# Loading and projecting Wk ahead of the folded weight product in an eight-core attention and FFN kernel

## What was changed

Wk is loaded first and cast by ScalarE (ACT), and all eight K blocks of PRE run before M; the first four accumulate tile by tile as Wk arrives. x chunks 2 and 3 get buffers of their own and load among Wk's tiles. WxT and Ww come next. Ww is loaded in column halves of 256 rows, so both halves of M's computation follow arriving tiles, on 8 banks instead of 7. The constants that the first transposes need (idn, gcol, bcol) are issued on ScalarE's queue, the others on SyncE's later. Wr, Wv and Wo follow; the broadcast loads of the scales (sc1, sc2) come after Wo instead of after Wv. POOL casts WxT, Wr, Wv and two tiles of Wo; DVE casts the other six in slot 0. PRE ends with two Z and four R blocks. Slot 0 takes two Z blocks and R blocks 4 to 7 (these from slot 1). Slot 0 has no dequantization: its three tiles are spread over slots 12 to 14.

The diff, without buffer and semaphore declarations:

```diff
-PRE = ([("Z", i) for i in range(2)] + [("K", i) for i in range(4)] + [("Z", i) for i in range(2, 4)]
-       + [("K", i) for i in range(4, 8)] + [("R", i) for i in range(4)])
+PRE = [("K", i) for i in range(8)] + [("Z", i) for i in range(2)] + [("R", i) for i in range(4)]
...
     p = s // 2 + 1
-    blks = [("V", 2 * s), ("V", 2 * s + 1)]
+    if s == 0:
+        blks = [("Z", 2), ("Z", 3), ("V", 0), ("V", 1), ("R", 6), ("R", 7)]
+    else:
+        blks = [("V", 2 * s), ("V", 2 * s + 1)]
...
         blks += [("Z", 2 * s + 2), ("Z", 2 * s + 3)]
-    if 0 < s and p < NCH // 2:
+    if 1 < s and p < NCH // 2:
...
     FILL[NCH - 1][3 + _i] = [("F", _i)]
+LEAD = [[("O", 2 * s - 2), ("O", 2 * s - 1)] if s else [("R", 4), ("R", 5)] for s in range(NCH)]
...
 for _s in range(NCH):
-    if _s:
-        ORDER += [("O", 2 * _s - 2), ("O", 2 * _s - 1)]
+    ORDER += LEAD[_s]
...
 XT = [[s + 4] if s + 4 < NCH else [] for s in range(NCH)]
-DQ = [list(range(3 * s, 3 * s + 3)) for s in range(NCH)]
+DQ_N = [0] + [3] * 11 + [4] * 3 + [3]
+DQ = [list(range(sum(DQ_N[:s]), sum(DQ_N[:s + 1]))) for s in range(NCH)]
...
+    def tx_bank(c):
+        return op.bitcast(BF16) if c in (1, 3) else tbb
...
+    def x_home(c):
+        if c in (2, 3):
+            return xq[c - 2], 1, d_xq[c - 2]
+        return xb[c % 2], (c // 2 if c >= 4 else 1), d_x[c % 2]
...
     def sync_prog(e):
         def x_load(c):
-            if c >= 2:
-                e.wait_ge(s_xn, c - 1)
-            e.dma_start(out=xb[c % 2][:, :],
-                        in_=x[L * c:L * (c + 1), :]).then_inc(d_x[c % 2], 16)
+            dst, _, done = x_home(c)
+            if c >= 4:
+                e.wait_ge(s_xn, 1 + (c - 4) if c < 6 else c - 1)
+            e.dma_start(out=dst[:, :], in_=x[L * c:L * (c + 1), :]).then_inc(done, 16)
...
+        def wk_load(n):
+            if n >= NRA:
+                e.wait_ge(s_ck, n - NRA + 1)
+            e.dma_start(out=wsa[n % NRA][:, :],
+                        in_=Wk[128 * n:128 * (n + 1), :]).then_inc(d_wa[n % NRA], 16)
...
+        def ww_load(n):
+            h, j = n // 4, n % 4
+            r = 8 + n
+            if r - NRA < 8:
+                e.wait_ge(s_ck, r - NRA + 1)
+            else:
+                e.wait_ge(s_cw, r - NRA - 7)
+            e.dma_start(out=wsa[r % NRA][:, :].rearrange("q (a f) -> q a f", a=2),
+                        in_=Ww[256 * j:256 * (j + 1), 512 * h:512 * (h + 1)].rearrange(
+                            "(a q) f -> q a f", q=128)).then_inc(d_wa[r % NRA], 16)
...
+        def wb_load(n):
+            if n >= NRB:
+                e.wait_ge(s_cp, n - NRB + 1)
+            src = (WxT, Wr, Wv, Wo)[n // 8]
+            e.dma_start(out=wsb[n % NRB][:, :],
+                        in_=src[128 * (n % 8):128 * (n % 8 + 1), :]).then_inc(d_wb[n % NRB], 16)
...
         x_load(1)
-        for dst, src in ((idn, c_ID), (gcol, gc), (bcol, bc), (cU, c_U), (msk, c_MSK),
-                         (g2col, g2c), (b2col, b2c), (b1col, b1c)):
-            e.dma_start(out=dst[:, :], in_=src).then_inc(d_const, 16)
+        for n in range(3):
+            wk_load(n)
+        x_load(2)
+        wk_load(3)
+        x_load(3)
+        for n in range(4, 8):
+            wk_load(n)
+        for j in range(4):
+            wb_load(2 * j)
+            ww_load(j)
+            wb_load(2 * j + 1)
...
                         in_=bw[None, 512 * h:512 * (h + 1)]).then_inc(d_bw, 16)
-        for n in range(16):
-            if n >= NRD:
-                e.wait_ge(s_cd, n - NRD + 1)
-            src = (WxT, Ww)[n % 2]
-            e.dma_start(out=wsd[n % NRD][:, :],
-                        in_=src[128 * (n // 2):128 * (n // 2 + 1), :]).then_inc(d_wd[n % NRD], 16)
-        x_load(2)
-        x_load(3)
-        for n in range(32):
-            if n >= NRP:
-                e.wait_ge(s_cp, n - NRP + 1)
-            src = (Wk, Wr, Wv, Wo)[n // 8]
-            e.dma_start(out=wsp[n % NRP][:, :],
-                        in_=src[128 * (n % 8):128 * (n % 8 + 1), :]).then_inc(d_wp[n % NRP], 16)
-            if n == 10:
-                x_load(4)
-            if n == 18:
-                x_load(5)
-            if n == 23:
-                e.wait_ge(d_scl, 32)
-                e.dma_start(out=sc1[:, :], in_=s1b_d.unsqueeze(1).broadcast_to(
-                    [8, 16, 4096])).then_inc(d_sc, 16)
-                e.dma_start(out=sc2[:, :], in_=s2b_d.unsqueeze(1).broadcast_to(
-                    [32, 4, D])).then_inc(d_sc, 16)
+        for n in range(4, 8):
+            ww_load(n)
+        for dst, src in ((cU, c_U), (msk, c_MSK), (g2col, g2c), (b2col, b2c), (b1col, b1c)):
+            e.dma_start(out=dst[:, :], in_=src).then_inc(d_const, 16)
+        for n in range(8, 16):
+            wb_load(n)
+        x_load(4)
+        for n in range(16, 24):
+            wb_load(n)
+        x_load(5)
+        for n in range(24, 32):
+            wb_load(n)
+        e.wait_ge(d_scl, 32)
+        e.dma_start(out=sc1[:, :], in_=s1b_d.unsqueeze(1).broadcast_to(
+            [8, 16, 4096])).then_inc(d_sc, 16)
+        e.dma_start(out=sc2[:, :], in_=s2b_d.unsqueeze(1).broadcast_to(
+            [32, 4, D])).then_inc(d_sc, 16)
...
             if s == 0:
-                e.wait_ge(s_cp, 32)
+                e.wait_ge(s_cp, 26)
+                e.wait_ge(s_co, 6)
...
                 w1_load(e, 2)
-            dq_store(e, DQ[s][0])
+            for t in DQ[s][:1]:
+                dq_store(e, t)
...
     def tensor_prog(e):
-        e.wait_ge(d_const, 128)
+        e.wait_ge(d_c0, 48)
...
         tensor_xT(e, 1)
+        e.wait_ge(s_xnf, 2)
         for k in range(KSL):
-            e.wait_ge(s_cd, 2 * k + 2)
-            for m in range(7):
-                ins = e.matmul(mbanks[m], wO[:, D * k + 128 * m:D * k + 128 * (m + 1)],
-                               wV[:, D * k:D * k + 512], start=(k == 0), stop=(k == KSL - 1),
-                               skip_group_check=True)
+            e.wait_ge(s_ck, k + 1)
+            for m in range(4):
+                for q in range(2):
+                    f0 = D * k + 128 * (2 * m + q)
+                    ins = e.matmul(pb[m][:, 256 * q:256 * (q + 1)], wK[:, f0:f0 + 128],
+                                   xn_fm[0][:, k, :], start=(k == 0 and q == 0),
+                                   stop=(k == KSL - 1), skip_group_check=True)
                 if k == KSL - 1:
-                    ins.then_inc(s_Mmm, 1)
-        for m in range(7, 16):
-            i, h = (7, 0) if m == 7 else (m - 8, 1)
-            e.wait_ge(s_Mev, m - 6)
+                    ins.then_inc(s_mm["K"], 1)
+            if k == 2:
+                tensor_xT(e, 2)
+        tensor_xT(e, 3)
+        for blk in PRE[4:8]:
+            tensor_block(e, blk)
+        def m_mul(h, m, k):
+            if k == 0:
+                if h:
+                    e.wait_ge(s_Mev, m + 1)
+                elif m == 2:
+                    e.wait_ge(s_xnf, 4)
+                elif m >= 4:
+                    e.wait_ge(s_k, m + 1)
+            ins = e.matmul(mbanks[m], wO[:, D * k + 128 * m:D * k + 128 * (m + 1)],
+                           wV[:, D * k + 512 * h:D * k + 512 * (h + 1)], start=(k == 0),
+                           stop=(k == KSL - 1), skip_group_check=True)
+            if k == KSL - 1:
+                ins.then_inc(s_Mmm, 1)
...
+        for h in range(2):
+            kb = (6, 4)[h]
             for k in range(KSL):
-                ins = e.matmul(mbanks[m % 7], wO[:, D * k + 128 * i:D * k + 128 * (i + 1)],
-                               wV[:, D * k + 512 * h:D * k + 512 * (h + 1)], start=(k == 0),
-                               stop=(k == KSL - 1), skip_group_check=True)
-            ins.then_inc(s_Mmm, 1)
-            if m == 11:
-                tensor_xT(e, 2)
-            if m == 14:
-                tensor_xT(e, 3)
+                if h == 0:
+                    e.wait_ge(s_cp, k + 1)
+                e.wait_ge(s_cw, 4 * h + k // 2 + 1)
+                if k < kb:
+                    for m in range(8):
+                        m_mul(h, m, k)
+            for m in range(8):
+                for k in range(kb, KSL):
+                    m_mul(h, m, k)
         e.wait_ge(s_Mev, 16)
-        for blk in PRE:
+        for blk in PRE[8:]:
...
     def tensor_xT(e, c):
         e.wait_ge(s_xn, c + 1)
-        if 0 < c < 5:
-            e.wait_ge(s_xnf, c)
+        if c >= 2:
+            e.wait_ge(s_xnf, c - 1 if c < 4 else c)
...
         for k in range(KSL):
-            ins = e.transpose(tbb[:, 128 * k:128 * (k + 1)], xn_tm[:, 128 * k:128 * (k + 1)],
+            ins = e.transpose(tx_bank(c)[:, 128 * k:128 * (k + 1)], xn_tm[:, 128 * k:128 * (k + 1)],
...
             if idx == 0:
-                e.wait_ge(s_cp, 32)
+                e.wait_ge(s_cp, 26)
+                e.wait_ge(s_co, 6)
...
             e.wait_ge(s_xnf, 2 * p + 2)
-            if idx == 0:
-                e.wait_ge(s_cp, 8 if kd == "K" else 16)
```

(109 more changed lines are left out.)

## The program it belongs to

```python
xn = (x - mu) / jnp.sqrt(var + EPS) * ln_g + ln_b      # x is layernormed once before this
w = jax.nn.sigmoid(xn @ Wx @ Ww + bw)
k = xn @ Wk;  v = xn @ Wv;  r = jax.nn.sigmoid(xn @ Wr)

def step(state, inp):
    kt, vt, wt, rt = inp
    state = (1.0 - wt)[..., None] * state + kt[..., None] * vt[..., None, :]
    return (state, jnp.einsum('bhd,bhde->bhe', rt, state))

y = outs @ Wo
x = x + _layernorm(attn(_layernorm(x)))
h = _layernorm(_layernorm(x)) * ln_gamma + ln_beta
z = silu(h @ dequant(fc1_q) + fc1_bias) @ dequant(fc2_q) + fc2_bias
x = x + _layernorm(_layernorm(x) + 0.5 * z)
```

## Baseline

| what | before |
|---|---|
| median of the runs | 952.94 us |
| the profiled execution: its time, its span | 953.08 us, 951.5 us |
| PE busy | 883.5 us (93%) |
| PE busy, windows 0-31, 31-62, 62-85 us | 10.33, 23.44, 22.93 us |
| first M matmul, first matmul of PRE | at 18.83, 62.06 us |
| first matmul of slot 0, slot 1, slot 2 | at 91.62, 126.80, 154.44 us |
| last Wv cast, first and last Wo cast on POOL, begin | at 85.08, 99.90, 109.72 us |
| ACT's R activations in PRE, Exp, Ln, Exp of each block | 0.60, 0.63, 0.63 us |

### Its profile

The page is one execution under the profiler, slowest core; times in us unless marked ns, Lnnn a source line. Parts: engine busy times, 40 slices in busy tenths (PEclk is TensorE's granted clock), DMA queues, the critical chain, the costliest instruction groups (busy, mean ns, idle before and its releaser), DMA issues.

```text
span 951.5 us, 18408 instructions; the slowest of 8 cores (943.8 to 951.5 us)
## 1 busy us (share of the span) xinstructions
PE 883.5 (93%) x6280; PEld 468.4 (49%) x6280; DVE 445.1 (47%) x868; ACT 367.1 (39%) x595; POOL 266.9 (28%) x309
## 2 busy tenths in 40 slices
PE   2688389999999999999889999999999999999996
PEld 1246146666666666665544444444444444444442
DVE  5330278888888888867674245200322003210123
ACT  0236137475757565665643311144012420044111
POOL 2164423333333333322220016210234003420041
PEclk9999679999999999999979999999999999999999
DMA  8999744555455554447978982130012201210011
GB/s 234 323 310 247 251 156 145 178 179 166 153 171 178 170 148 144 152 146 244 253 257 252 318 270 89 45 89 1 23 67 85 49 1 45 89 44 1 1 66 45
DMA packets 56535, 137.61 MB, mean 145 GB/s; under 512 B 21978, under 2 KB 22106, under 8 KB 55292
## 3 DMA queue, kind: packets, MB, share of 16 engines
q1 hardware_dynamic: 56380, 136.29, 46.0%
q0 software_dynamic: 64, 0.13, 0.1%
HBM read 102.98 MB, written 33.69 MB: 144 GB/s over the span
## 4 chain that ended last, share of the span: by engine, by line
PE 73%; DVE 9%; DMA 9%; issue 5%; POOL 1%; ACT 1%; SPq 1%; DVEq 0%; POOLq 0%; ACTq 0%
PE pb L715 23%; PE up L681 15%; PE op L681 7%; PE pb L547 7%; PE pb L518 6%; PE pb L532 6%; DMA wsp<-Wo 3%; DVE xn_fm L780 3%; PE up L559 2%; DMA wsp<-Wk 2%; DMA wsp<-Wr 1%; DMA wsp<-Wv 1%; DMA wsd<-Ww 1%; DVE bn L860 1%; DVE ktil L810 1%
## 5 line engine op out<-in xcount | busy, mean ns | idle before, releaser
L715 PE MATMUL pb<-fw,fh 128*128 128x512 bf16 x1024 | 221.7, 379 | 0.0
L715 PEld LDWEIGHTS pb<-fw,fh 128*128 128x128 bf16 x1024 | 100.2, 98 | 120.8
L681 PE MATMUL up<-fxn,fw 128*128 128x512 bf16 x664 | 150.5, 379 | 0.0
L958 DVE SCALAR_TENSOR_TENSOR ft<-pb,ft 128x512 f32<-128x512 f32 x32 | 22.1, 690 | 235.1 <-PE pb L715 231.0
L681 PEld LDWEIGHTS up<-fxn,fw 128*128 128x128 bf16 x664 | 64.9, 98 | 78.1
L1100 ACT ACTIVATE fh<-up,b1col 128x512 bf16<-128x512 f32 x83 | 57.0, 687 | 102.0 <-PE up L681 102.0
L1116 ACT ACTIVATE fo<-ft,rs 128x1024 f32<-128x1024 f32 (+1 forms) x17 | 20.1, 1187 | 181.5 <-POOL rs L1229 181.5
L681 PE MATMUL op<-fxn,fw 128*128 128x512 bf16 x328 | 77.5, 379 | 0.0
L1046 ACT ACTIVATE Eb<-up 128x454 bf16<-128x454 f32 x128 | 63.0, 546 | 37.3 <-PE up L559 37.3
L1219 POOL TENSOR_SCALAR rs<-mv 128x1 f32<-128x1 f32 x16 | 3.9, 245 | 238.6 <-DVE mv L968 238.5
L886 DVE SCALAR_TENSOR_TENSOR dqw<-dqi,sc 128x1024 bf16<-128x1024 int32 x48 | 58.3, 1217 | 10.2 <-DMA dqi<-q 10.2
(11 more groups left out here) (107 smaller groups left out, 1185.3 us busy)
## 6 DMA issues: line engine op xcount, KB each, us to landing
dqi<-q SPq DMA_DIRECT2D x58, 512.0 KB, 5.7
w_d<-dqw SPq DMA_DIRECT2D x48, 256.0 KB, 3.0
xb<-x SPq DMA_DIRECT2D x16, 512.0 KB, 3.8
xr<-x SPq DMA_DIRECT2D x16, 512.0 KB, 4.7
u_d<-xr SPq DMA_DIRECT2D x16, 512.0 KB, 6.3
fw<-w_d SPq DMA_DIRECT2D x4, 2048.0 KB, 12.5
fu<-u_d SPq DMA_DIRECT2D x16, 512.0 KB, 4.1
out<-fo SPq DMA_DIRECT2D x15, 512.0 KB, 2.9
```

What stands on the lines that cost most here:

```text
L681: ins = e.matmul(bank, fw1[:, c0:c0 + 128], fx[:, 512 * k:512 * (k + 1)], start=(k == 0), stop=(k == KSL - 1), skip_group_check=True)
L715: ins = e.matmul(pb[i % 4], fh[:, 512 * k + 128 * j:512 * k + 128 * (j + 1)], fw2[:, D * k + 512 * hf:D * k + 512 * (hf + 1)], start=(k == ...
L958: e.scalar_tensor_tensor(out=tl, in0=pb[i % 4], scalar=0.5, op0=ALU.mult, in1=tl, op1=ALU.add).then_inc(s_t, 1)
```

## On the chip

Faster: a run takes 1.3% less time than it did.

The kernel after takes 941.1 us, against 953.34 us for the kernel before timed beside it. The ratio is 0.9867 with a 95% interval of 0.985 to 0.9885, a gain of 12 to 13 us. In a later comparison the unchanged kernel after took 938.74 us against 951.24 us, a ratio of 0.9875 (0.9858 to 0.9891). One of the four runs behind the 941.1 us, at 1002.98 us, ran at a lower granted clock on all cores; it counts in the median but not in the ratio. The forecast was 926 us, with a range of 915 to 936 us.

A forecast was written before the change was run, and what follows sets the result against it. The prediction took the kernel as PE bound in its middle and the FFN, with its first 154 us set by transfers. It summed 952.9 - 28 (slot 2 sooner) + 1 (slot 14) = 926 us, range 915 to 936 us.

The forecast's parts named there:

- slot 0 was held up by Wo behind the scales and by a dequantization in front of pev: Before slot 2: waits of 21.43 us for Wo behind the scale broadcasts and 7.81 us at the last pev product.
- M ends at about 58 us and slot 0 starts at about 73 us: Prologue: M ends about 58 us, R waits for Wr until about 65, slot 0 starts about 73 instead of 91.62 us.
- K's 15 us as hidden under transfers: Prologue: K's eight blocks, about 15 us of matmuls, run on PE under Wk's and x's transfers.
- slot 0 with the blocks of R and Z moved into it is limited by ACT and takes 28 us: Slot 0: four R and two Z blocks more make it ACT bound; about 28 us rather than 35.
- slot 1 takes 24 us, because it loses 7 us of PE work and waits 4 us for scales, x and quantized tiles: Slot 1: 24 us, with four R blocks fewer (7 us) and some 4 us waiting for loads queued behind Wo.
- the rest keeps its length: From slot 2 on: lengths unchanged, apart from about 1 us in slot 14.
- the clock as the way to a slower kernel: Slots 0 and 1: idle PE halves the clock, 43 us of matmuls double, about 965 us; slower by over 0.2%: 0.03.
- a fourth dequantization costs 1 us in slot 14: Slot 14: it gets a fourth dequantization and grows by about 1 us.
- 28 us on the slowest core: Start of slot 2: near 126 us instead of 154.44 us, 28 us sooner.

## Afterwards

### Why the forecast was right in its direction and wrong in its size

The main cause of the measured gain is that slot 0 is no longer held up by transfers. With the scale broadcasts behind Wo and no dequantization in slot 0, and nothing else of the change, the kernel took 942.54 us against 951.53 us (0.9902), 9 of the 12 to 13 us. With Wk first and the rest of the new prologue, but with the broadcasts ahead of Wo, all of Wo cast by POOL and dequantizations in slot 0 again, it took 952.01 us against 951.24 us (1.0009): nothing gained. The early prologue is worth 3 us or so on top of the relief (slot 3 starts at 158.7 to 160.6 us with both, at 163.8 us with the relief alone), and the intervals of these two ratios, 0.985 to 0.9885 and 0.9883 to 0.9922, touch. Which part of the relief counts for how much was not tried.

- **That slot 0 was held up by Wo behind the scales and by a dequantization in front of pev: right.** The forecast named both waits, and gave slots 0 and 1 together 52 us instead of 63. The median core took 52.2 us (slot 2's start at 132.9 less slot 0's at 80.7), where it took 60.3 before.
- **That M ends at about 58 us and slot 0 starts at about 73 us: wrong, the largest error.** The forecast took M's end from the volume of weights to load and counted K's 15 us as hidden under transfers. It didn't add up PE's own work. K's first half, the loop over Wk's tiles, began at 19.18 us on the slowest core, on chunk 1's scaled transpose. K's two halves have 64 matmuls each, which take 7.15 us at full clock, and M is 128 matmuls that occupied PE from 44.46 to about 72 us, 27.6 us without a gap. So M could not end before 19.2 + 14.3 + 27.6 = 61 us even without any wait, an estimate from these rows, and 60.9 us is where M ended before the change. Waits and the clock added 11 us. The loop ran at the pace of Wk's tiles to 31 us; the second half of K waited 2.4 us for chunk 3 and then took 9.72 instead of 7.15 us, with a granted clock of 0.50 from 35 to 38 us and 1.00 from 41 us. M ended at 68.2 us on the median core (72.0 on the slowest), 10 us late. From there to slot 0 it took 12.5 us instead of the forecast 15, for R waited for no weight, and slot 0 started at 80.7 us (84.48 on the slowest core), 7.7 us late (11.5).
- **That slot 0 with the blocks of R and Z moved into it is limited by ACT and takes 28 us: right in the number (27.9 us), in part in the cause.** The chain of waits of the slowest core passes through ACT's activations from 77.6 to 93.4 us. Behind them come eight Z matmuls that took 3.2 us at a low clock (0.76 on average from 91 to 98 us), and then DVE, with 2.5 us of the Wo casts that the change gave it. With two R blocks moved out again slot 0 took 28.3 us: they were not on that chain. Whether slot 0 is shorter without DVE's casts was not tried.
- **That slot 1 takes 24 us, because it loses 7 us of PE work and waits 4 us for scales, x and quantized tiles: the number (23.7 us) met by luck.** Those waits did not come: one wait of 0.6 us for a transfer on one core, none on the other seven. PE stood for DVE instead, four times and 4.5 us in all on the slowest core.
- **That the rest keeps its length: wrong, for 2.5 us.** Slot 2 took 27.6 us instead of 25.1. Slot 1, without its four R blocks, left PE idle between DVE's steps. The granted clock went to 0.61 from 130 to 140 us, and the next O matmuls took 5.30 us for 15, where 15 take 3.40 us in the slot behind. With two R blocks back in slot 1 its successor took 25.3 us, but slot 1 itself took 25.0 instead of 23.7 us, and the kernel was not faster. The Trainium skill tells in "TensorE: Matmul & The Clock Gate", in the section on HAM oscillation, of a kernel in which waits for DMA between bursts of matmuls made each next burst start at the low clock. This trace shows the same result behind shorter waits, for DVE and of 1.6 us at most on the slowest core, with 0.61 of 2.4 GHz, which is a mixture of the levels 2.4 and 1.2 GHz. The forecast had named the clock as the way to a slower kernel, with 43 us of matmuls doubled and about 965 us (926 + 43 is 969). It fell only in stretches.
- **That a fourth dequantization costs 1 us in slot 14: mis-sized, it cost about 4 us.** From slot 15's start to the first FFN matmul it took 14.4 us instead of 10.5. The forecast counted DVE's 1.2 us of work, but not the 2.44 us of waiting for the store that frees the tile's buffer, nor that DVE's state update and the FFN's input scaling stand behind it. With the tile done three slots earlier the stretch took 10.3 us and the kernel 935.61 us (0.9819).

The account on the median core: 18.9 us won at the start of slot 2, where the forecast had 28 us on the slowest core (17.1 us were won on that one, 154.44 less 137.39), less 2.6 us lost in slot 2 (16.3 at slot 3), less some 3.5 us on the way into the FFN (16.9 at slot 15, 13.4 at its first matmul), and 12 to 13 us at the end.

### What to carry to other kernels

Before reordering work ahead of a stage, find what ends the stage. If that is a transfer or a cast that the reordering doesn't touch, an early start turns into an equally long wait; here 12 us of it vanished in one slot. When work is promised to be hidden under transfers, add up the engine's own work from its new start: the later of the two sums counts. Work that is moved to a quiet stage has to be priced with the wait for its buffer and with all that stands behind it in the engine's order, and when work is taken from a stage, look whether TensorE still has enough there, or the next stage can pay in clock (2.3 us here).

### What the runs showed of the hardware

The constants for the first transposes were issued on ScalarE's queue at 1.06 to 2.44 us, ahead of all weights, yet they landed later than in the kernel before: PE's first transpose, whose input POOL had ready at 11.0 us, began at 13.16 us and waited for them, where it had begun at 10.80 us before, on constants too. The timeline of the kernel after:

```profile
1.99 0.45 ACTq L1060 DMA_DIRECT2D bcol<-bc  x1
...
9.81 1.19 POOL L1261 TENSOR_SCALAR xn_tm<-xb,rs 128x1024 bf16<-128x1024 f32 x1 [0.18 <-POOL rs L1256]
...
13.16 1.01 PE L561 MATMUL tb<-idn,xn_tm 128*128 128x128 bf16 x8 [13.16 <-DMA bcol<-bc]
```

The Trainium skill says in "DMA: Bandwidth & Descriptors", in the section "Issuing engines are not separate DMA queues", that transfers issued by different engines run on the same 16 DMA engines and interleave. The trace is in line with that: the 432 packets of the second queue moved 0.04 MB, and the last of the three constants landed 10.9 us after its issue, while x and Wk were moving. Wk's loads also began sooner than any weight before (at 2 us instead of 7 us), so the queue and the earlier weights can't be told apart here. What these 2 us cost at the end of the kernel was not tried.

The stretch in which the kernel before loads the broadcast scales, 85 to 98 us, moved only 167 GB/s at a full DMA share (1.01), where plain weight tiles moved 311 GB/s from 62 to 85 us. With the broadcasts behind Wo and nothing else of the prologue changed, the stretch from 85 to 97 us moved 327 GB/s, and the one with the broadcasts, 97 to 104 us, 174 GB/s: the low rate goes with them. Their place in the stream therefore counted for more than their 1.25 MB.
